# Order of two transfers in the preparation, and of the last quarter of a block's sum against an experts' part

### What is the reference?

```python
x = x + gat(layernorm(x), src, dst)        # attention over edges, softmax per target node
x = x + top2_experts_gelu(layernorm(x))    # 8 experts, 256 -> 512 -> 256
h = layernorm(x)
x = x + relu(h @ W + segment_sum((h @ M)[src], dst))
# each of 8 experts: two hidden layers with batch norm and relu, weighted by softmax gates
x = x + dense_experts(layernorm(x))
```

### What was edited?

In `prepare`, ScalarE issues the transfer of the last block's 106 rows ahead of the transfer of the 6144 others (each row is 1 KB), instead of behind it. In `sums_and_experts`, the fourth part of the experts of the last four blocks comes ahead of the fourth quarter of block 0's sum on TensorE, ScalarE and VectorE; the mean, variance and normalisation of block 0 then come after that part instead of within it.

```diff
@@ prepare, block.scalar
             act.wait_ge(e_in, after(16 * EDGE_PARTS))
+            act.wait_ge(pool_step, after(1))
+            act.dma_start(c.res[0:z.LAST, T - 1, :], x[(T - 1) * P:z.N, :]).then_inc(x_in, 16)
             act.dma_start(c.res[:, 0:T - 1, :],
                           x[0:(T - 1) * P, :].rearrange("(t p) d -> p t d", p=P)).then_inc(x_in, 16)
-            act.wait_ge(pool_step, after(1))
-            act.dma_start(c.res[0:z.LAST, T - 1, :], x[(T - 1) * P:z.N, :]).then_inc(x_in, 16)
@@ sums_and_experts, block.tensor
             for k in range(Q):
-                add_up(quarter(lo, hi, k), quarter(lo, hi, k + 1), 0)
-                if k == Q - 1:
-                    close_sum(0, Q)
+                if k < Q - 1:
+                    add_up(quarter(lo, hi, k), quarter(lo, hi, k + 1), 0)
                 part(NQ - 1, k)
+            add_up(quarter(lo, hi, Q - 1), hi, 0)
+            close_sum(0, Q)
             for j in range(Q):
                 part(NQ, j)
@@ block.scalar
             for k in range(Q):
-                if k == Q - 1:
-                    deviate(NQ)
                 part(NQ - 1, k)
                 if k == 0:
                     store(NQ - 2)
+            deviate(NQ)
             part(NQ, 0)
@@ block.vector
             for k in range(Q):
-                match(quarter(lo, hi, k), quarter(lo, hi, k + 1), 0)
+                if k < Q - 1:
+                    match(quarter(lo, hi, k), quarter(lo, hi, k + 1), 0)
                 late(NQ - 1 if k > 0 else NQ - 2, k)
-                if k == Q - 1:
-                    finish(NQ * Q, 0, 0)
-                part(NQ - 1, k, NQ * Q, NQ)
+                part(NQ - 1, k, None, None)
+            match(quarter(lo, hi, Q - 1), hi, 0)
             late(NQ - 1, 0)
+            finish(NQ * Q, 0, 0)
+            moments(NQ, NQ * Q)
+            normal(NQ)
             part(NQ, 0, None, None)
```

### What did one profiled run look like?

The page is one execution under the profiler, slowest core; times in us unless marked ns, Lnnn a source line. Parts: engine busy times, 40 slices in busy tenths (PEclk is TensorE's granted clock), DMA queues, the critical chain, the costliest instruction groups (busy, mean ns, idle before and its releaser), DMA issues. The chain is left out here.

```text
span 5432.5 us, 85868 instructions
## 1 busy us (share of the span) xinstructions
PE 4018.5 (74%) x17950; PEld 2681.9 (49%) x17951; DVE 2290.8 (42%) x5853; ACT 1625.0 (30%) x4163; POOL 3436.6 (63%) x3577
## 2 busy tenths in 40 slices
PE   5566676677776677732999448989998988796877
PEld 3355555555555555532666424555555544453534
DVE  5555556655566655664222512323332322222211
ACT  2234444444444444443332501212121211120112
POOL 0577777776666665525222077777777777777774
PEclk8778888888888977855999768999999998897989
DMA  3344443333333333313222665555555555555553
GB/s 96 96 108 108 108 108 106 107 106 97 92 94 93 94 88 84 79 27 128 83 91 83 221 202 157 162 160 158 162 158 159 159 161 160 156 162 158 158 159 109
DMA packets 372947, 678.48 MB, mean 125 GB/s; under 512 B 158034, under 2 KB 225729, under 8 KB 372763
## 3 DMA queue, kind: packets, MB, share of 16 engines
q0 software_dynamic: 201152, 594.94, 39.3%
q1 hardware_dynamic: 136098, 50.25, 3.8%
q10 hardware_dynamic: 35641, 32.63, 1.9%
HBM read 616.23 MB, written 62.24 MB: 125 GB/s over the span
## 5 line engine op out<-in xcount | busy, mean ns | idle before, releaser
L1855 POOL DMA_INDIRECT sums_and_experts_rows<-rows_sums,sums_and_experts_idx x1760 | 1720.6, 978 | 591.7 <-issue 563.3
L590 POOL DMA_INDIRECT attend_bounded_rows<-rows_attention,attend_bounded_idx x1568 | 1484.4, 947 | 806.5 <-issue 635.7
L810 PE MATMUL attend_bounded_accp<-attend_bounded_msg,attend_bounded_oh 128*128 128x260 f32 x3904 | 1232.0, 484 | 347.7 <-DVE attend_bounded_msg L872 347.7
L810 PEld LDWEIGHTS attend_bounded_accp<-attend_bounded_msg,attend_bounded_oh 128*128 128x128 f32 x3904 | 943.6, 248 | 560.6 <-issue 364.7
L1904 PE MATMUL sums_and_experts_accp<-sums_and_experts_rows,sums_and_experts_oh 128*128 x1752 | 688.5, 430 | 395.5 <-SPq L1871 345.0
L2043 ACT ACTIVATE sums_and_experts_hid<-sums_and_experts_up,all_aff 128x512 f32<-128x512 f32 (+1 forms) x416 | 311.2, 752 | 1054.5 <-PE sums_and_experts_up L1945 561.1
L769 ACT ACTIVATE attend_bounded_msg<-attend_bounded_rows,attend_bounded_msg 128x64 f32<-128x64 f32 x1952 | 519.3, 337 | 288.8 <-DVE attend_bounded_msg L869 283.1
L1905 PE MATMUL sums_and_experts_accp<-sums_and_experts_rows,sums_and_experts_oh 128*128 x1752 | 531.3, 303 | 0.0
L1904 PEld LDWEIGHTS sums_and_experts_accp<-sums_and_experts_rows,sums_and_experts_oh 128*128 x1752 | 185.5, 106 | 699.3 <-issue 569.8
L872 DVE TENSOR_TENSOR attend_bounded_msg<-attend_bounded_rows,attend_bounded_weight 128x768 f32<-128x768 f32 x488 | 465.4, 954 | 16.8
L764 ACT ACTIVATE attend_bounded_oht<-attend_bounded_tp 128x512 bf16<-128x512 bf16 x488 | 279.6, 594 | 637.8 <-PE attend_bounded_tp L792 634.7
(11 more groups left out here) (261 smaller groups left out, 3958.1 us busy)
## 6 DMA issues: line engine op xcount, KB each, us to landing
sums_and_experts_rows<-rows_sums,sums_and_experts_idx POOLq DMA_INDIRECT x1760
attend_bounded_rows<-rows_attention,attend_bounded_idx POOLq DMA_INDIRECT x1568
experts_gelu_rows<-slot_rows SPq DMA_DIRECT2D x28, 516.0 KB, 3.8
collect_y<-results POOLq DMA_DIRECT2D x14, 896.0 KB, 7.4
rows_sums<-collect_thirds SPq DMA_DIRECT2D x7, 1344.0 KB, 5.2
src_runs<-src_units SPq DMA_DIRECT2D x438, 2.0 KB
sums_and_experts_own<-turned_rows ACTq DMA_DIRECT2D x53, 128.0 KB, 2.5
rows_attention<-project_rows SPq DMA_DIRECT2D x7, 910.0 KB, 4.4
```

The costliest lines, as they stand in the source:

```text
L590: pool.indirect_dma_start(rows[u][:, k, :], None, tab, bass.IndirectOffsetOnAxis(ap=idx[u][:, k:k + 1], axis=0)).then_inc(gathered[u][k * ...
L810: last = pe.matmul(accp[:, 0:H * A], oh[u % 2][h][:, k, :], msg[h][:, k, :, :].rearrange("p h a -> p (h a)"), start=(h == 0 and k == 0), s ...
L1855: pool.indirect_dma_start(rows[k][:, u, :], None, tab, bass.IndirectOffsetOnAxis(ap=idx[:, u, k:k + 1], axis=0)).then_inc(gathered[u], 16)
```

### How fast was the old version?

| | before |
|---|---|
| median of 3 runs (lowest, highest) | 5407.22 us (5405.2, 5418.94) |
| the profiled execution, and its span | 5434.27 us, 5432.5 us |
| busy: PE, DVE, ACT, POOL | 74%, 42%, 30%, 63% |
| PE clock granted, mean | 0.856 of full speed |
| gathers of the sums, L1855, x1760 | 1720.6 us busy, 978 ns each |
| ScalarE's DMA queue (q10) | 35641 packets, 32.63 MB, 1.9% of 16 engines' span |
| PE busy tenths in the last 8 of 40 slices | 9 8 7 9 6 8 7 7 |

### Did it help?

The kernel now needs 0.55% less time.

The changed kernel took 5384.25 us (median of 8 runs, 5374.48 to 5392.78) against 5413.97 us for the kernel before in the same comparison: a ratio of 0.9945, 95% interval 0.9931 to 0.9959. A second comparison, further on, gave 0.9964 (0.9951 to 0.9976). The change makes the kernel faster, by 0.55% in the one and 0.36% in the other; neither interval reaches 1.

A forecast was written before the change was run, and what follows sets the result against it. The prediction took the chain of turned edge lists, copied by ScalarE, to bound the preparation and GpSimd's gathers the end. Gains of 17 and 6 us sum to 23 us, giving 5384 us, between 5371 and 5401 us.

The forecast's parts named there:

- The small transfer's issue holds ScalarE for 19.8 us: In the preparation: issued behind the large transfer it holds ScalarE 19.81 us; issued first, both take about half a microsecond.
- ScalarE's copies begin some 19 us earlier: In the preparation: copies of turned edge lists, which can't begin before 34.0 us in the old order, start some 19 us earlier.
- late weight loads keep 2 us of it: In the preparation: small weight loads that land late may keep 2 us, leaving a gain of 17 us.
- the rows of `x` don't become the bound: In the preparation: the large transfer's 6144 rows need about 18 us on 16 engines and land near 34 us.
- Two parts of the experts in a row fill the ring of 8 gather buffers: At the end: with parts 3 and 4 adjacent, GpSimd fills 8 units by 5336.9 us and stands until near 5350.
- the last gather comes 13.3 us later: At the end: GpSimd's wait for a free unit makes the last gather 13.3 us later.
- The normalisation of block 0: At the end: no longer hidden, it costs 2.8 us to the aggregate and some 2.3 us to the turned rows.
- A lower clock after the idle time: At the end: a lower clock after the idle time costs 1 us.
- The end gains 6 us: At the end: 25.2 us of fourth part hidden, less 13.3, 5.1 and 1 us, leaves 6 us.
- The sum of 23 us: Whole kernel: 17 us from the preparation and 6 us from the end, giving 5384 us.

The follow-up runs named there:

- second comparison: The changed kernel, unaltered, run once more beside the kernel before: 5393.03 us against 5413.87 us, ratio 0.9964 (0.9951 to 0.9976).

### Why was the prediction right, and where it was off?

The prediction was 5384 us (5371 to 5401): the preparation would gain 17 us and the end of the kernel 6 us, taken off a median of 5407.22 us. Measured were 5384.25 us in one comparison and 5393.03 us in another, with the kernel before at 5413.97 and 5413.87 us there, so 29.7 and 20.8 us were gained. The main cause is that ScalarE is no longer held in the preparation: with the two transfers exchanged and nothing else, the next phase began at 51.77 us instead of 68.89, and the kernel took 0.9972 of its time before (0.9961 to 0.9983), some 15 us. The new order at the end gained 3.6 to 6.0 us by the traces; alone it took 0.9991 of the time before (0.9980 to 1.0002), which by itself is not clear of no change.

- *The small transfer's issue holds ScalarE for 19.8 us because the large one is ahead of it.* Right. Issued first it took 0.54 us, and the large one behind it 0.43 us. With the large transfer cut in two equal halves in the old order, the second half's issue was held for 6.02 us as well, and the small one's until 33.4 us; so it is the work ahead on the same queue that holds an issue, not the shape of the small transfer. SyncE's issues went on at 0.42 to 0.63 us each meanwhile. The Trainium skill, in "DMA: Bandwidth & Descriptors", section "Issuing engines are not separate DMA queues", says that transfers started by different engines run on the same DMA engines, and that starting them from several saves only the sequencer's time to initiate them, usually small beside the transfer. By that the saving would be small; here the initiating took 19.81 us, and the measurement decides.
- *ScalarE's copies begin some 19 us earlier, late weight loads keep 2 us of it, and the rows of `x` don't become the bound: 17 us.* The 17 us came out (17.55), but its two terms did not. The copies began 17.1 us earlier, since ScalarE, no longer held, now waited for TensorE's first product and began at 16.98 us instead of 34.11. From the first copy to the next phase it took 33.07 us instead of 33.49, so nothing was kept behind it. The two errors of about 2 us cancelled, which is luck. That the rows of `x` are not the bound is right: the next phase still starts 1.5 us behind the preparation's last copy.
- *Two parts of the experts in a row fill the ring of 8 gather buffers, GpSimd stands until TensorE frees one, and the last gather comes 13.3 us later.* Right: it stood for 13.4 us in one wait, and the last gather came 12.5 us later. The sum of block 0 closed 14.0 us later (89.35 us after the third part's start instead of 75.4). The other 1.5 us need not be a cost of the order: in the changed kernel's trace the last unit's products ran at half clock (0.63 us each instead of 0.38), and so they did in a trace of the old order. With the fourth part moved behind 7 of the last 15 units, GpSimd waited for TensorE 0.3 us in all, the sum closed after 75.4 us again, and the stretch from the third part's start to the end was 109.9 us instead of 123.8.
- *The normalisation of block 0, hidden until now, comes into the open for 5.1 us.* Right: 4.7 us.
- *A lower clock after the idle time costs 1 us.* This term was too small: 3.1 us. The stretch from the copies of block 0's turned rows to the end took 29.8 us instead of 26.7, as the clock was granted at 0.51, the 1.2 GHz level, for the first 8.9 us. With 16 matmuls of zeros in the wait ahead of it, it was 1.00 there and the stretch 26.7 us. The Trainium skill, in "TensorE: Matmul & The Clock Gate", section "What's actually happening", says that the throttled state is the default and that activity releases it; the trace agrees, with 0.50 ahead of the 16 matmuls and 1.00 behind them.
- *The end gains 6 us.* In the first pair of traces it gained 25.4 - 14.0 - 4.7 - 3.1 = 3.6 us. Two other traces of the old order, with the transfers alone exchanged and with the large transfer in halves, took 128.9 and 129.8 us for the stretch from the third part's start to the end, instead of 127.4, and three of the new one 123.8 each; so the gain was 3.6 to 6.0 us, and the forecast lies at its upper end.
- *The sum of 23 us.* The two ends gained 17.5 and 3.6 to 6.0 us, together 21.1 to 23.5, a ratio of 0.9961 to 0.9957. The first comparison showed 0.9945 (0.9931 to 0.9959), the second 0.9964 (0.9951 to 0.9976). That the first median met 5384 so closely is in part chance: 23 us off that comparison's 5413.97 would have been 5391 us. The attention phase, the same instructions in all kernels, took between 2097.5 and 2135.5 us in eight traces, 2097.5 and 2127.7 us in two of the changed kernel itself; its mean granted clock was 0.88 in the shortest and 0.84 in the longest. In the first pair of traces this alone makes 38 of 59.8 us. Why the clock is granted differently from one execution to the next is open.

### What carries over to other kernels?

An issue is not free: a small transfer put behind a large one on the same queue can hold the engine that issues it (here for 19.8 us), and with it all that the engine computes next; issue the small one first. To issue it from an engine that has nothing to compute is another way, which no run here tried. When work that doesn't feed a bounded ring of buffers is moved ahead of work that empties it, count how long the ring lasts: two parts of 46 us together overran 8 units of 5 us; with 7 units between the two parts they did not, and this end gained 17.5 us instead of 3.6. Compare the stretches that a change touches, not whole profiled executions: one untouched phase differed by up to 38 us here. And take a stretch from more than one trace where you can: the old order at the end took 127.4, 128.9 and 129.8 us in three.

### What did the runs show of the hardware?

- The time for which an issue is held depends on what the queue has ahead of it: 6.02 us for 3072 rows of 1 KB behind 3072 others, 19.8 us for 106 rows behind 6144; the 106 rows behind both halves were let go at 33.4 us and behind the whole at 34.0 us.
- Where the fourth part stood behind 7 of the last 15 units, about 4.5 us with next to no work on TensorE were followed by 8.9 us at a granted clock of 0.50, though these 8.9 us were dense with work and the clock had been 1.00 ahead of the wait. With 16 unused products of 512 columns in the wait the clock rose from 0.50 ahead of it to 0.95 in it and 1.00 behind it.
- The same instructions of the attention phase cost TensorE 1429 us of busy time at a mean clock of 0.88 and 1507 us at 0.84, in two executions of the same code.
